# First attention: one PSUM slot for the scores and two for everything else, where one ring of three served all

**Profile.** How to read it: one execution, slowest core, us unless ns; L and a number is a source line. 1 busy time by engine, 2 the same in 40 slices (tenths; PEclk the granted TensorE clock), 3 DMA queues, 4 the chain that set the end, 5 groups by cost and what they waited for, 6 DMA issues and landing times.

```text
span 1505.0 us, 40070 instructions
## 1 busy us (share of the span) xinstructions
PE 1242.3 (83%) x14676; PEld 886.7 (59%) x14676; DVE 1114.1 (74%) x3616; ACT 814.8 (54%) x1971; POOL 686.7 (46%) x1042
## 2 busy tenths in 40 slices
PE   5489889998999988989987899778989899548780
PEld 2355545555455554555555899657777778447670
DVE  5588687886888868878775665548898988755666
ACT  1145555554555545555555465259887767326663
POOL 3023232233333333333223554447767878664664
PEclk9689999999999999999999899969888867668995
DMA  4665726557265572564761211011221112222335
GB/s 113 103 105 78 122 40 98 89 90 122 34 95 99 82 120 40 88 109 69 123 209 30 89 55 35 25 51 48 59 65 33 41 47 76 101 68 81 88 85 174
DMA packets 73892, 123.37 MB, mean 82 GB/s; under 512 B 17534, under 2 KB 46083, under 8 KB 72800
## 3 DMA queue, kind: packets, MB, share of 16 engines
q1 hardware_dynamic: 63896, 104.97, 36.7%
q0 software_dynamic: 7616, 13.59, 2.8%
q10 hardware_dynamic: 2184, 2.25, 0.7%
HBM read 30.40 MB, written 17.60 MB: 32 GB/s over the span
## 4 chain that ended last, share of the span: by engine, by line
PE 39%; DVE 34%; POOL 9%; ACT 6%; issue 6%; DMA 3%; DVEq 2%; SPq 0%; ACTq 0%; POOLq 0%
DVE first L843 7%; PE A L640 6%; DVE S L846 5%; PE S L1099 5%; PE S L622 4%; PE S L611 4%; DVE tA L822 3%; POOL xq L1468 2%; PE A L1106 2%; DMA Qp<-mT 2%; DVE tB L823 2%; PE S L1659 2%; PE S L603 2%; POOL big L897 2%; PE A L1670 1%
## 5 line engine op out<-in xcount | busy, mean ns | idle before, releaser
L727 ACT ACTIVATE P<-S 128x512 f32<-128x512 f32 (+3 forms) x768 | 330.5, 491 | 287.5 <-PE S L622 285.2
L622 PE MATMUL S<-Qp,Kp 121*128 121x512 f32 (+3 forms) x768 | 259.4, 397 | 37.8 <-DMA Qp<-mT 10.7
L907 POOL TENSOR_SCALAR_AFFINE_SELECT P<-P 128x256 f32<-128x256 f32 x256 | 112.0, 440 | 376.5 <-ACT P L727 375.6
L846 DVE CUSTOM_DVE_ANT_0 S<-S,later 128x512 f32<-128x512 f32 (+3 forms) x512 | 239.1, 515 | 53.3 <-PE S L611 52.0
L611 PE MATMUL S<-Kp,Qp 120*128 120x512 f32 (+3 forms) x768 | 244.9, 392 | 30.5 <-DMA Kp<-big 16.3
L622 PEld LDWEIGHTS S<-Qp,Kp 121*128 121x128 f32 x768 | 139.2, 192 | 122.0 <-issue 22.5
L843 DVE TENSOR_REDUCE first<-S 128x1 f32<-128x512 f32 x256 | 164.5, 683 | 56.4 <-PE S L611 55.9
L611 PEld LDWEIGHTS S<-Kp,Qp 120*128 120x128 f32 x768 | 134.2, 196 | 113.1 <-issue 50.3
L640 PE MATMUL A<-P,V 128*9 128x256 f32 (+1 forms) x2816 | 176.8, 347 | 4.0 <-POOL P L907 4.0
L640 PEld LDWEIGHTS A<-P,V 128*9 128x9 f32 x2816 | 64.2, 90 | 71.1 <-issue 32.8
L2264 POOL DMA_INDIRECT yq<-yq,id x71 | 70.5, 993 | 53.1 <-DVE id L2221 23.4
(11 more groups left out here) (358 smaller groups left out, 2570.0 us busy)
## 6 DMA issues: line engine op xcount, KB each, us to landing
Qp<-big SPq DMA_DIRECT2D x63, 256.0 KB
Kp<-big SPq DMA_DIRECT2D x62, 256.0 KB
Qp<-big SPq DMA_DIRECT2D x63, 128.0 KB
Kp<-big SPq DMA_DIRECT2D x62, 128.0 KB
xq<-xq SPq DMA_DIRECT2D x71, 72.0 KB
yb<-yq SPq DMA_DIRECT2D x8, 528.0 KB, 7.1
big<-in_w SPq DMA_DIRECT2D x4, 1024.0 KB, 9.9
big<-vt SPq DMA_DIRECT2D x32, 128.0 KB
```

What stands on the lines that cost most here:

```text
L622: te.matmul(S[s][:, 512 * h + c:512 * h + 512], K[0:121, h, 128 * kb:128 * kb + 128], Q[0:121, h, 512 * qh + c:512 * qh + 512], start=True ...
L727: se.activation(k.P[(w.n - 1) % NP0][:, h, c:512], S[s][:, 512 * h + c:512 * h + 512], ACT.Exp, scale=SCALE0).then_inc(p.done("st").h, 1)
L846: ins = ve.tensor_tensor_reduce(out=of, in0=of, in1=k.later[:, 512 - n:512], scale=1.0, scalar=-3e38, op0=ALU.add, op1=ALU.max, accum_out= ...
L907: ge.affine_select(P[:, :, c:c + 128], P[:, :, c:c + 128], [[0, 2], [1, 128]], ALU.is_ge, 0.0, base=0, channel_multiplier=-1).then_inc(p.s ...
```

**Starting point.**

- median of three runs: 1507.89 us (1500.41 to 1508.76)
- profiled execution, its own time: 1506.77 us
- its span: 1505.0 us
- busy over the span: PE 83%, DVE 74%, ACT 54%, POOL 46%
- busy from 240 to 340 us, within the first attention: PE 90.77, DVE 83.05, ACT 55.06 us of 100
- granted TensorE clock in that stretch: 1.00

**Task.**

```python
q = jnp.concatenate([q_content, q_rope], axis=-1)
k = jnp.concatenate([k_content, k_rope], axis=-1)
scores = jnp.einsum('bhqd,bhkd->bhqk', q, k) * scale
scores = jnp.where(causal[None, None], scores, -jnp.inf)
attn = jax.nn.softmax(scores, axis=-1)
out = jnp.einsum('bhqk,bhkd->bhqd', attn, v)
```

**Modification.** In the first attention `st` gets S2 as a ring of one ("E"). Everything else goes round S0 and S1, a ring of two ("M"). So a half of `st` waits for the exponential of the same half of the `st` before it, and an `mx` waits for the entry two back among the maxima and the other work. The order of the items and all instructions stay the same; the later stages keep the ring of three.

```diff
-        self.order = Order({"S": 3, "A": 2, "C": 1, "P": 1, "L": 1, "V": 1, "X": 2})
+        self.order = Order({"M": 2, "E": 1, "S": 3, "A": 2, "C": 1, "P": 1, "L": 1, "V": 1, "X": 2})
+        self.E = self.S[2]
...
             if i == 0 and u > 0:
-                o.add("mxT", u - 1, ring="S")
+                o.add("mxT", u - 1, ring="M")
             if u < NU:
-                o.add("mx", u, *pieces[i], ring="S")
+                o.add("mx", u, *pieces[i], ring="M")
...
-                    pend.append(o.add("st", u, qh, kb, max(0, 128 * (kb - 4 * qh)), ring="S"))
+                    pend.append(o.add("st", u, qh, kb, max(0, 128 * (kb - 4 * qh)), ring="E"))
...
-                te.matmul(S[s][:, 512 * h + c:512 * h + 512], K[0:121, h, 128 * kb:128 * kb + 128],
+                te.matmul(p.E[:, 512 * h + c:512 * h + 512], K[0:121, h, 128 * kb:128 * kb + 128],
...
-                se.activation(k.P[(w.n - 1) % NP0][:, h, c:512], S[s][:, 512 * h + c:512 * h + 512], ACT.Exp, scale=SCALE0).then_inc(p.done("st").h, 1)
+                se.activation(k.P[(w.n - 1) % NP0][:, h, c:512], p.E[:, 512 * h + c:512 * h + 512], ACT.Exp, scale=SCALE0).then_inc(p.done("st").h, 1)
```

More of the change, by code:

```diff
@@ L224, in more_room, with pieces @@
             self.xT.append(p.sb(st, f"xrT{q}", [128, 512]))
-    def pieces(self, o, b, h):
+    def pieces(self, o, b, h, ring):
         o.add("ln1", b, h)
@@ L232, in pieces @@
         yield
-        o.add("rT", b, h, ring="S")
+        o.add("rT", b, h, ring=ring)
         yield
-        self.slot["rl", b, h] = o.add("rl", b, h, ring="S").slot
+        self.slot["rl", b, h] = o.add("rl", b, h, ring=ring).slot
         yield
@@ L238, in pieces @@
         yield
-        self.slot["rk", b, h] = o.add("rk", b, h, ring="S").slot
+        self.slot["rk", b, h] = o.add("rk", b, h, ring=ring).slot
         o.add("rpos", b, h)
@@ L393, in order @@
         pend, tails = [], []
-        routes = {(b, h): self.route.pieces(o, b, h) for b in range(B - 1) for h in range(2)}
+        routes = {(b, h): self.route.pieces(o, b, h, "M") for b in range(B - 1) for h in range(2)}
         def maxima(u, i):
             if i == 0 and u > 0:
-                o.add("mxT", u - 1, ring="S")
+                o.add("mxT", u - 1, ring="M")
             if u < NU:
-                o.add("mx", u, *pieces[i], ring="S")
+                o.add("mx", u, *pieces[i], ring="M")
         pieces = [(qt, part) for qt in range(7, -1, -1) for part in range(qt // 4 + 1)]
@@ L414, in tail @@
             yield
-            o.add("oT", u, ring="S")
+            o.add("oT", u, ring="M")
             if u % 8 == 7:
@@ L418, in tail @@
                     yield
-                    o.add("aT", u // 8, k, ring="S")
+                    o.add("aT", u // 8, k, ring="M")
                     yield
-                    o.add("wo", u // 8, k, ring="S")
+                    o.add("wo", u // 8, k, ring="M")
         def attend(u):
@@ L440, in beside @@
                 for kind in NEXT.get((u % 8, step), ()):
-                    o.add(kind, b, ring="S" if kind in ("xnT", "kv", "kvT", "v", "cq", "ck") else None)
+                    o.add(kind, b, ring="M" if kind in ("xnT", "kv", "kvT", "v", "cq", "ck") else None)
             if n < 2 * B:
                 for kind, name, i in TURNS.get((u % 4, step), ()):
-                    o.add(kind, n // 2, n % 2, name, i, ring="S" if kind == "rope" else None)
+                    o.add(kind, n // 2, n % 2, name, i, ring="M" if kind == "rope" else None)
         def first(*kinds):
@@ L448, in first @@
                 if isinstance(kind, tuple):
-                    o.add(kind[0], 0, 0, *kind[1:], ring="S" if kind[0] == "rope" else None)
+                    o.add(kind[0], 0, 0, *kind[1:], ring="M" if kind[0] == "rope" else None)
                 else:
-                    o.add(kind, 0, ring="S" if kind in ("fuse", "xnT", "kv", "kvT", "v", "cq", "ck") else None)
+                    o.add(kind, 0, ring="M" if kind in ("fuse", "xnT", "kv", "kvT", "v", "cq", "ck") else None)
         first("fuse", "ln1", "ln2", "ln3", "ln4", "xnT", ("rope", "cq", 0), ("spin", "cq", 0), ("high", "cq", 0), "kv", ("rope", "cq", 1),
@@ L988, in exponentials @@
             o.add("R", ring="S")
-        one, two = (self.route.pieces(o, B - 1, h) for h in range(2))
+        one, two = (self.route.pieces(o, B - 1, h, "S") for h in range(2))
         beside = {0: (one, two), 1: (one, two), 2: (one, two), 3: (one,), 4: (one, two), 5: (one, two), 6: (one, one, one, two),
```

**Outcome.** Slower: a run takes 2.8% more time than it did.

| | before | after |
|---|---|---|
| median | 1508.72 us (10 runs, 1500.41 to 1518.6) | 1553.69 us (10 runs, 1544.6 to 1558.97) |
| ratio | 1 | 1.0285, 95% interval 1.0249 to 1.032 |
| profiled execution, its span | 1505.0 us | 1557.0 us |

A forecast was written before the change was run, and what follows sets the result against it. It took TensorE (about 90% busy) and VectorE (about 80%), waiting for one another, as the bound, with ScalarE hardly holding TensorE up. Terms -7, +5 and +5 us made +3 us: 1511 us, between 1493 and 1533.

The forecast's parts named there:

- the prediction's sum: First attention: -7 us from scores' waits for VectorE, +5 us in regular steps, +5 us behind ScalarE's copies; +3 us in all.
- That the scores' second half would make up for its first: Full steps: first half starts later, second ends about as before, 1.81 us; 0.0 to 0.2 us each, some 100 steps, +5 us.
- What a score behind a copy costs: Scores behind ScalarE's 28 copies of rotated heads: held about 0.4 us each, 11 us, half hidden, +5 us.
- That -7 us would come from the scores' waits for VectorE: First attention: half of the 14.2 us in the two largest rows counted, since around a rotation VectorE itself is the limit.
- What was not in the sum: Other work between the maxima: an item was said to wait for the same reader as before; no term given.
- The other side: First attention: waits for VectorE vanish wholly, looser maxima keep it from starving, ScalarE keeps up; about 1490 us; faster 0.26.

**Why the prediction was wrong.**

The prediction was 1511 us, within 0.5% of before as the likeliest case, with 1493 to 1533 us as the range. The kernel took 1553.69 us, 2.85% more than before.

The main cause is the wait of each score for the exponential one step back. In the kernel before, 27% of the score halves started ahead of that exponential's end. With a third PSUM bank for the scores in the changed kernel, so that a half waits three halves back and the ring of two for the other work stays, it took 1514.82 us, 39 us less than the change. With this wait alone added to the kernel before, it took 23.6 us more (1530.91 against 1507.36 us), up to 18 of which can be the added wait instructions' own (an estimate: 200 score halves start 0.14 us behind their exponential there, in the change 0.05 us). The ring of two for all other work, added alone, cost 3.6 us (interval -1.7 to 10.4). Both added together cost 39.9 us, 2.76%. In the trace of the change the 47.8 us of the first attention are 18.5 us around the scores that ScalarE's copies hold up, some 9 us at the three ck products, and some 20 us left for the plain steps; the prediction's sum was +5, 0 and +5 us for these, and -7 us for waits that vanish.

- **That the scores' second half would make up for its first.** This is the step that failed. The prediction let the next score's first half start 0.24 us later, and its second half end where it ended before, 1.81 us after the score ahead began, and so put a plain step at 0.0 to 0.2 us. It ended at 2.08 us. Two durations were wrong. An exponential was taken as 2.06 / 4 = 0.52 us, which is the pace of four in a row; its own length, which the handshake has to sit out, is 0.597 us, and the score starts 0.053 us later. And the second half was given 0.35 us, about half of a pair's 0.63; a half that starts by itself takes 0.50 us. So a full step costs 0.27 us. The number of such steps was foreseen, some 100: in 105 steps of the trace after, both halves start within 0.1 us behind the exponential. And half of their cost was to be hidden without a reason given; from 81 to 808 us TensorE had been busy for 657.87 of 726.60 us, so a delay of TensorE was mostly a delay of the stage. The kernel before already showed both lengths, where a score half and its exponential stand alone:

```profile
403.48 0.49 PE L622 MATMUL S<-Qp,Kp 121*128 121x512 f32 x1
404.07 0.60 ACT L727 ACTIVATE P<-S 128x512 f32<-128x512 f32 x1 [0.77 <-PE S L622]
```

  The Trainium skill, page "ScalarE: Activation LUTs", section "What ACT_TABLE_LOAD costs", gives an ACTIVATE without pointer operands 186 ns + 0.833 ns per element, and says that ACTIVATEs back to back overlap by about 93 ns. By an estimate from that page 512 elements take 613 ns alone and come 520 ns apart; the trace agrees within 9% (597 ns alone, starts 477 to 493 ns apart).

- **What a score behind a copy costs.** The prediction put the scores behind ScalarE's copies of rotated heads at 28 x 0.4 us, half of it hidden, another +5. The mechanism was right: ScalarE follows one order, waits for VectorE's rotation, copies for 1.06 us, and the next score now stands behind all of it. The size was not. Of the 42.7 us that TensorE waited for exponentials after, 24.5 us are 23 waits of this kind, up to 1.7 us each; from two halves ahead of these scores to four behind, the stage took 18.5 us more than in the same places before. Part of this is TensorE's clock. The scores no longer stop for VectorE on the way there, so all of the delay falls into one wait, and behind six of these waits of 1.7 us the product for the next rotated head found the clock at its 1.2 GHz level and took 3.2 to 3.6 us instead of 1.93. One of the six, before (first line) and after, with the granted clock (last but two columns):

```profile
409.36 1.93 PE L603 MATMUL S<-mid,rope_ck 128*128 128x512 f32 x4
...
422.84 0.99 PE L623 MATMUL S<-Qp,Kp 121*128 121x512 f32 x2 [1.71 <-ACT P L728]
423.84 3.30 PE L604 MATMUL S<-mid,rope_ck 128*128 128x512 f32 x4
...
424.30:427.70 3.40, 3.40 (x6) 1.35 (x4) 2.25 (x6) 0.42 (x2) 0.80 (x2) 0.50 0.66 88
```

  With the scores' wait alone added to the kernel before, whose scores do stop for VectorE, the longest wait for an exponential was 0.9 us, these products took 27.0 us in all as before (27.2; the change 35.6), and the same places grew by 5.3 us instead of 18.5.

- **That -7 us would come from the scores' waits for VectorE.** These waits did vanish (14.2 us in the two largest). But the work behind them met the same VectorE: oT waits 6.3 us for the rotation's reader, the maxima 3.8 us instead of 1.1. VectorE's work stayed at 579 to 580 us in a stage 48 us longer. No gain is left that can be seen.

- **What was not in the sum: the ring of two where two entries of other work follow each other.** The prediction took the waits of such entries for unchanged. Before, the ck product came three entries after a score, so it waited for ScalarE; now it comes two entries after oT, whose reader stands behind the rotation on VectorE. With this wait alone the three ck units grew by 10.1 us. With the ck product a step later the changed kernel took 11.5 us less by the medians (1542.16 us). The same product before and after, with the idle time that it waited and the granted clock (last but two columns):

```profile
395.01 1.88 PE L585 MATMUL S<-mid,wkd 128*128 128x512 f32 x4
...
394.00:398.00 4.00, 3.79 (x29) 1.88 (x27) 3.27 (x11) 1.45 (x3) 0.41 (x1) 1.00 0.00 0
```

```profile
407.51 3.50 PE L586 MATMUL S<-mid,wkd 128*128 128x512 f32 x4 [1.31 <-DVE at L867]
...
407.20:410.60 3.40, 3.09 (x5) 1.51 (x5) 1.04 (x5) 0.00 (x0) 0.00 (x0) 0.50 0.00 0
```

  TensorE had been idle for 0.91 us ahead of oT and 1.31 us ahead of ck; then its clock was granted at 0.50, the 1.2 GHz level, and the product took 3.50 us instead of 1.88.

- **The clock as a cause of its own?** From 85 us on, the half clock covers 47.8 us of the stage after and 20.5 us before; by an estimate from the two levels, 27 us more of it cost at most 14 us. Two groups of products account for 13 us: those for rotated heads with 35.6 us instead of 27.2, and ck with 10.5 instead of 5.6, all behind single waits of 1.3 to 1.7 us that the change makes. With the scores' wait alone there were 10.2 us of half clock and the stage still grew by 29 us; with both waits added to the kernel before there were 23.9 us, and the loss was 39.9 us. So the clock is about a quarter of what the change lost, but a loss of this size does not need it. The Trainium skill, page "TensorE: Matmul & The Clock Gate", section "A second HAM failure mode: psum-queue depth-cycling", says that frequent short idle times between groups of matmuls, made by cycling through PSUM, let the clock swing between its levels. The swing is there (3.50 against 1.88 us at ck); that frequent short idle times make it is not borne out here: with the scores' wait alone TensorE stood idle before scores for 64.6 us, against 37.8 before and 52.8 after, and had the least half clock of the three, 10.2 us.

- **The other side.** The prediction's way to the other side was a gain to 1490 us, with waits for VectorE gone and ScalarE keeping up. ScalarE is busy for 54% of the time and still does not keep up: what counts is the delay from a score to its exponential's end, not its share.

**What to carry to other kernels.**

A buffer of one is priced by latency: the time from the start of the producer's instruction to the end of the consumer's, alone, plus the restart, compared with the time until the producer comes round again; the pace of a merged row of several instructions is too short for it. Before a ring is split, count in the trace how many entries start ahead of the event that they would have to wait for, and by how much (here 27%, 68 us in sum); for what remains of the ring, look for entries that then follow each other with no other kind between. Waits that vanish at one place can gather in one longer wait at the next, here 1.7 us instead of 0.9. A wait put in for an experiment can cost an instruction of its own: compare how long behind its event the waiting instruction starts, there and in the kernel that is to be explained. An engine at half load that follows one order with copies that wait for a third engine is no quick reader.

**What the runs showed of the hardware that was not expected.**

A half of a score (512 columns) that starts by itself, behind a wait, is 0.495 to 0.504 us long in the steps shown (0.467 to 0.503 us for most of them over the stage after), where each of two that follow each other is 0.389 to 0.399 us long and the pair is through in 0.63 us. So a wait between the two halves costs more than its own length. Ends of matmuls are modelled, but the exponentials confirm it: the first starts 0.43 to 0.44 us after a half of a pair and 0.54 us after a half that stood alone (824.253 us for the one that started at 823.715).

A second wait ahead of a score stands as an instruction of its own in TensorE's queue, 0.05 us long, and the score then starts 0.13 to 0.15 us behind the exponential instead of 0.05 to 0.06 us (200 and 224 halves in the two traces).
